# ScalarE makes the source one-hots of the strips in a four-network graph kernel

## The chip, the cores and the metric

The kernel runs on one core of one Trainium2 chip. Its time is the device time in microseconds (us) of one execution; where several runs are given, the median. The engines are TensorE (PE, with its weight loads shown apart as PEld), VectorE (DVE), ScalarE (ACT), GpSimd (POOL) and SyncE (SP). They run in parallel and wait for one another through counting semaphores; each takes its own instructions strictly in order.

## The reference

Four graph networks are applied one after another to 3125 nodes of 256 features, over 53125 edges sorted by target; behind each stands a residual sum and a layer norm.

```python
edge_index = jnp.stack([src, dst])
x = _layernorm(x + _L0_gnn_ref(x, edge_attr_64, src, dst, ...), axis=-1)   # attention
x = _layernorm(x + _L1_gnn_ref(x, edge_index, edge_weight, W, b), axis=-1)  # two hops
x = _layernorm(x + _L2_gnn_ref(x, edge_weight1, W, b, src, dst), axis=-1)   # SAGE
x = _layernorm(x + _L3_gnn_ref(x, W, b, src, dst), axis=-1)                 # three hops

# L1, each hop:
msg = jax.ops.segment_sum(norm[:, None] * h[src], dst, num_segments=N)
h = (1.0 - ALPHA) * msg + ALPHA * x
# L2:
msg = feat[src] * eweight
agg = jax.ops.segment_sum(msg, dst, num_segments=n)
# L3, each of three hops (no weight on the edges):
h = h * norm
h = jax.ops.segment_sum(h[src], dst, num_segments=n)
h = h * norm
```

The hops of the last network have no weight on an edge, so each is a product with one and the same matrix that counts the edges between two nodes.

## The kernel before, in words

The nodes are held in 25 blocks of 128, the edges in 416 tiles of 128, eight tiles making a group: 52 groups. After the attention pass (about the first 800 us) come three passes that gather: GCN1, GCN2 and SAGE (`GROUPED`), and then the three hops of the last network, which gather nothing.

A gathering pass runs over 26 iterations `i` of two groups each. For each tile GpSimd issues one indirect DMA (L834) that fetches the source rows into one of two slots of `gath`; so 416 of them a pass, 16 an iteration, and ahead of every second group a small copy of indices (L828). VectorE makes for each tile a one-hot of the targets times the edge weight (L1922); TensorE multiplies the rows by it (`group_sums`, L1394, 32 matrix products a group in two halves), and VectorE adds the sum to `acc` (L2013). GpSimd may reuse half a slot when TensorE has read it. Three iterations behind (`LAG`) the finished block of nodes is worked off: ScalarE stages it (L985, in SAGE L984 too), TensorE turns or multiplies it, VectorE scales it (`rows_step`), TensorE turns it back and ScalarE copies it (`turn_block`: L997, in SAGE L994), TensorE multiplies it by the layer's weights (L1458), VectorE makes the statistics, ScalarE the root (`roots`, L958), VectorE the norm (L2105), ScalarE the table row (L1028) or, in SAGE, two copies (L1033, L1034).

In GCN2 and SAGE (`BUILDS`) the matrix of counts is built beside it, in strips: two an iteration, 52 in GCN2 and 48 in SAGE. A strip `(i, k)` needs, for each of its two halves of four tiles, source one-hots `oh_src` (L2127: eight instructions, 128x128 each, comparing `iota_f` with a column of `src_lo`) and key one-hots `oh_key` (L2130: eight, 128x400 each). VectorE makes both in `strip_onehots`. TensorE multiplies them (`strip`, L1472) and ScalarE copies the result out of PSUM (`strip_copy`, L1045). The one-hots have two slots, so strip `s` may be prepared when strip `s-2` is done (`strip_done`). SyncE stores the strips' matrices.

The order of the work is written out by hand for each engine. ScalarE's functions are `early` for the first three iterations and `late` for the rest; there is no planner. TensorE's order in an iteration is: group 2i, the turn of block i-3, strip (i-1, 1), group 2i+1, the turn back and the product, strip (i, 0). VectorE's is: one-hots for group 2i+1, `strip_onehots(i, 0)`, sum of group 2i, rows of the block, one-hots for group 2i+2, `strip_onehots(i, 1)`, sum of group 2i+1, norm of the block.

Of the kernel before, what the change touches and what calls it, by code (L numbers as in the profile page):

```python
# [8 lines left out]
ALU = mybir.AluOpType  # L9
ACT = mybir.ActivationFunctionType  # L10
# [12 lines left out]
NG = -(-E // EG)  # L23
NG += NG % 2
EP = NG * EG
NT = NG * TG
# [20 lines left out]
ST = 4  # L47
# [9 lines left out]
PASS_NONE, PASS_VALUE, PASS_GCN1, PASS_GCN2, PASS_SAGE, PASS_SG1, PASS_SG2, PASS_SG3 = range(8)  # L57
# [4 lines left out]
BUILDS = [PASS_GCN2, PASS_SAGE]  # L62
# [7 lines left out]
def gnn_program(nc, a, out):  # L70
    ctx = ExitStack()
    with ctx:
# [27 lines left out]
        bias = sb("bias", [P, 4, D])  # L100
# [6 lines left out]
        src_lo = sb("src_lo", [P, NT])  # L107
# [11 lines left out]
        tile0_i = sb("tile0_i", [1, 2 * P], I32)  # L119
        iota_i = sb("iota_i", [P, P], I32)  # L120
        iota_f = sb("iota_f", [P, P])
# [38 lines left out]
        ONE = den_floor[:, HEADS:HEADS + 1]  # L160
# [59 lines left out]
        oh_src = [[t.bitcast(BF16).rearrange("p (t n) -> p t n", t=ST) for t in src_slots[2 * k:2 * k + 2]] for k in range(2)]  # L220
# [205 lines left out]
        def wait(eng, s, value):  # L426

            if not isinstance(value, int) or value > 0:
                eng.wait_ge(s, value)
# [429 lines left out]
        def _(act):  # L859
# [40 lines left out]
            def windows_path():  # L900
# [129 lines left out]
                def keep_y(b):  # L1030
# [3 lines left out]
                    nc.scalar.activation(h_rows[:, bass.ds(b, 1), :].rearrange("p a d -> p (a d)"), banks[:, B_TURN, UP], ACT.Copy,  # L1034
                                         scale=scale(NORM, b)).then_inc(u_ready, 1)

                def strip_copy(q, i, k):

                    n = BUILDS.index(q) * NG
                    act.wait_ge(strip_done, i * 2 + (n + k + 2))  # L1040

                    act.wait_ge(c_free, i // 2 + (BUILDS.index(q) * (NG // 4) + 1))
                    at = i % 2 * (2 * SW) + k * SW
                    for j, bank in enumerate(STRIP_BANKS):
                        last = nc.scalar.activation(c_build[:, :, bass.ds(at + j * KW, KW)],  # L1045
                                                    banks[:, bank, 0:SC].rearrange("p (c n) -> p c n", n=KW), ACT.Copy)
                    last.then_inc(strip_out, 1)
# [52 lines left out]
                for q in GROUPED:  # L1100
                    last_strips = strip_iterations(q) if q in BUILDS else 0

                    def early(i):
                        if not isinstance(i, int) or i:
                            strip_copy(q, i - 1, 1)
                        strip_copy(q, i, 0)

                    def late(i):
                        b = i - LAG
                        static = isinstance(i, int)  # L1110
                        stage_block(q, b)
                        if q in BUILDS and (not static or i <= last_strips):
                            strip_copy(q, i - 1, 1)
                        turn_block(q, b)
                        roots(q, b)
                        if q in BUILDS and (not static or i < last_strips):
                            strip_copy(q, i, 0)
                        finish_rows(q, b)
                        if q == PASS_SAGE and not (isinstance(b, int) and b == 0):
                            keep_y(b - 1)  # L1120

                    if q in BUILDS:
                        early(0)
                        with act.Fori(1, LAG) as i:
                            early(i)
                    peeled = LAG + 1 if q == PASS_SAGE else LAG
                    looped = last_strips - 1 if q in BUILDS else NG // 2
                    for i in range(LAG, peeled):
                        late(i)
                    with act.Fori(peeled, looped) as i:  # L1130
                        late(i)
                    for i in range(looped, NG // 2):
                        late(i)
                    for b in range(LOOPED, NB):
                        stage_block(q, b)
                        turn_block(q, b)
                        finish_block(q, b)
                        if q == PASS_SAGE:
                            keep_y(b - 1)
                    if q == PASS_SAGE:  # L1140
                        act.wait_ge(feat_turned, 1)
                        nc.scalar.activation(both_t[:, FC:2 * FC, :], banks[:, B_TURN, UP].rearrange("p (c n) -> p c n", c=FC), ACT.Copy
                                             ).then_inc(feat_copied, 1)
                        keep_y(NB - 1)
                    if last_strips == NG // 2:
                        strip_copy(q, NG // 2 - 1, 1)
                    if q == PASS_GCN1:
                        act.wait_ge(norm_ready, 1)
                        root(node[:, NORM2, :], node[:, OUTDEG, :], norm_root)
# [49 lines left out]
        def _(pe):  # L1199
# [90 lines left out]
            def windows_path():  # L1290
# [173 lines left out]
                def strip(q, i, k):  # L1464

                    n = BUILDS.index(q) * NG
                    pe.wait_ge(oh_strip, i * 2 + (n + k + 1))

                    pe.wait_ge(strip_out, i * 2 + (n + k + 1))
                    for j, bank in enumerate(STRIP_BANKS):  # L1470
                        for t in range(ST):
                            last = nc.tensor.matmul(banks[:, bank, 0:SC], oh_src[k][j][:, t, :], oh_key[k][:, j * ST + t, :],  # L1472
                                                    start=(t == 0), stop=(t == ST - 1))
                    last.then_inc(strip_done, 1)
# [137 lines left out]
        def _(dve):  # L1612
# [75 lines left out]
            V = nc.vector  # L1688
# [224 lines left out]
            def windows_path():  # L1913
# [200 lines left out]
                def strip_onehots(q, i, k):  # L2114

                    n = BUILDS.index(q) * NG
                    s = i * 2 + (n + k)
                    tile0 = [dve.value_load(tile0_i[0:1, bass.ds(s * 2 + j, 1)], min_val=0, max_val=NT - ST) for j in range(2)]

                    wait(dve, strip_done, s)  # L2120
                    for j in range(2):
                        last = V.scalar_tensor_tensor(key_tile[:, k, j * ST:(j + 1) * ST], dstrip[:, bass.ds(tile0[j], ST)],
                                                      strip_no[:, bass.ds(s * 2 + j, 1)], key1[:, bass.ds(tile0[j], ST)], ALU.is_equal, ALU.mult)
                    last.then_inc(key_done, 1)
                    for j in range(2):
                        for t in range(ST):
                            V.tensor_scalar(oh_src[k][j][:, t, :], iota_f[:, :], src_lo[:, bass.ds(tile0[j] + t, 1)], None, ALU.is_equal)  # L2127
                    dve.wait_ge(key_done, s + 1)
                    for t in range(2 * ST):
                        last = V.tensor_scalar(oh_key[k][:, t, :], key_iota, key_tile[:, k, t:t + 1], None, ALU.is_equal)  # L2130
                    last.then_inc(oh_strip, 1)
# [235 lines left out]
```

## Time and profile before

| What | Value |
|---|---|
| median of 3 runs | 3138.39 us (3123.34 to 3140.68) |
| the profiled execution | 3131.74 us, its span 3129.8 us |
| TensorE busy | 2392.8 us, 76% of the span |
| VectorE busy | 1961.7 us, 63% |
| GpSimd busy | 1682.8 us, 54% |
| ScalarE busy | 816.2 us, 26% |
| attention pass and what lies ahead of it | to about 800 us |
| GCN1 | about 800 to 1343 us |
| GCN2 | 1343 to 1917 us |
| SAGE | 1917 to about 2463 us |
| the last network | about 2488 us to the end |

The passes were told apart by the index copy with which GpSimd opens each of them. Busy shares are averages over stages that have different limits, so a share says little of what an engine holds up; what counts in a stage is whose work is never waited on by others and never waits itself.

### The profile page before, as it was taken

The page shows a single profiled execution, that of the slowest core. Times are in us where ns is not written, and L with a number is a line of the kernel's source. Part 1 is how long each engine was busy: PE and PEld are TensorE (multiplying, and loading weights), DVE is VectorE, ACT ScalarE, POOL GpSimd, SP SyncE. Part 2 cuts the span into 40 slices and gives each one's busy share as a digit, 9 for nine tenths or more (in the row PEclk, how much of TensorE's full clock was granted, in tenths as well). Part 3 has the DMA queues.
Part 4 walks back from the last instruction along what each step waited for, and adds up shares of the span by engine and source line. Part 5 has one row for each costly group of instructions (what it writes and reads, how often), then busy time and mean ns, then how long its engine had stood idle before and what let it go on. Part 6 is the DMA issues. An engine that isn't in the chain of part 4 may idle for free. (4 is left out here: it accounts for less than half of the span.)

```text
span 3129.8 us, 63626 instructions
## 1 busy us (share of the span) xinstructions
PE 2392.8 (76%) x17775; PEld 1893.2 (60%) x17775; DVE 1961.7 (63%) x5997; ACT 816.2 (26%) x1904; POOL 1682.8 (54%) x1779
## 2 busy tenths in 40 slices
PE   8788888887466556656667665677777699999998
PEld 6454444444455555545555554556666488888887
DVE  3688888886655555567888886788888421111222
ACT  3466676775000000001111111111111321111100
POOL 0677666661577777767777774777777300000000
PEclk9899999998677787778898887899989799999999
DMA  7898778772233333334444442443344222323332
GB/s 239 253 274 255 238 234 237 237 238 83 80 109 111 110 110 111 109 90 120 123 128 129 129 127 76 123 121 119 116 122 122 79 94 94 105 95 104 105 121 88
DMA packets 185889, 435.23 MB, mean 139 GB/s; under 512 B 43235, under 2 KB 89689, under 8 KB 185817
## 3 DMA queue, kind: packets, MB, share of 16 engines
q0 software_dynamic: 93184, 272.74, 29.7%
q1 hardware_dynamic: 89034, 158.35, 15.7%
q10 hardware_dynamic: 3600, 3.28, 0.3%
q8 instruction: 34, 0.56, 0.1%
q14 instruction: 37, 0.30, 0.0%
HBM read 390.51 MB, written 43.70 MB: 139 GB/s over the span
## 5 line engine op out<-in xcount | busy, mean ns | idle before, releaser
L834 POOL DMA_INDIRECT gath<-h_table,idx_slot x1248 | 1226.3, 983 | 371.4 <-issue 348.3
L1394 PE MATMUL banks<-onehot,gath 128*128 128x128 f32 x4992 | 799.6, 327 | 561.8 <-DMA gath<-h_table,idx_slot 531.9
L1394 PEld LDWEIGHTS banks<-onehot,gath 128*128 128x128 f32 x4992 | 741.9, 235 | 626.1 <-DMA gath<-h_table,idx_slot 472.7
L1597 PE MATMUL banks<-gath,misc 128*128 128x256 bf16 x1875 | 515.4, 275 | 0.0
L1597 PE MATMUL banks<-acc,misc 128*128 128x256 bf16 x2500 | 417.8, 276 | 8.6 <-DVE gath L2277 3.2
L2130 DVE TENSOR_SCALAR gath<-w_qkv 128x400 bf16<-128x400 f32 x800 | 281.5, 422 | 0.0
L1597 PEld LDWEIGHTS banks<-acc,misc 128*128 128x128 bf16 x2500 | 243.4, 98 | 49.0 <-DVE gath L2277 13.6
L832 POOL DMA_INDIRECT rh<-kv_table,idx_slot x208 | 216.9, 1043 | 99.0 <-issue 53.8
L832 POOL DMA_INDIRECT gath<-kv_table,idx_slot x208 | 213.4, 1026 | 95.1 <-issue 58.5
L1922 DVE TENSOR_SCALAR onehot<-iota_f,rel,ew_pad 128x128 f32<-128x128 f32 x832 | 225.0, 358 | 33.2 <-DVE x_rows L2105 19.0
L2013 DVE TENSOR_TENSOR acc<-acc,banks 128x256 f32 x156 | 64.7, 415 | 272.5 <-PE banks L1394 263.5
L2051 DVE SCALAR_TENSOR_TENSOR x_rows<-banks,node,x_rows 128x256 f32 (+1 forms) x50 | 24.2, 484 | 299.3 <-ACTq L1187 299.3
L1597 PE MATMUL banks<-rh,misc 128*128 128x256 bf16 x1250 | 204.7, 273 | 0.0
L1045 ACT ACTIVATE misc<-banks 128x400 f32 (+1 forms) x200 | 89.8, 500 | 424.1 <-PE banks L1472 418.0
L1597 PEld LDWEIGHTS banks<-gath,misc 128*128 128x128 bf16 x1875 | 185.0, 99 | 22.7
L1298 PE MATMUL banks<-w_qkv,w 64*128 64x512 f32 x424 | 153.7, 659 | 19.9 <-ACT onehot L927 12.8
L958 ACT ACTIVATE std<-mv,eps 128x1 f32<-128x1 f32 x75 | 22.1, 295 | 493.1 <-DVE mv L2084 493.1
L927 ACT ACTIVATE onehot<-banks,b1c 128x512 f32<-128x512 f32 x212 | 133.0, 678 | 11.8 <-PE banks L1298 11.7
L2127 DVE TENSOR_SCALAR gath<-iota_f,src_lo 128x128 bf16<-128x128 f32 x600 | 131.0, 303 | 0.3 <-issue 0.2
L1597 PEld LDWEIGHTS banks<-rh,misc 128*128 128x128 bf16 x1250 | 122.3, 98 | 14.1
L1936 DVE TENSOR_REDUCE rh<-prod 128x32 f32<-128x1024 f32 x104 | 126.9, 1220 | 3.6
L1472 PE MATMUL banks<-gath 128*128 128x400 bf16 x600 | 128.6, 354 | 0.0
(239 smaller groups left out, 3400.2 us busy)
## 6 DMA issues: line engine op xcount, KB each, us to landing
misc<-counts SPq DMA_DIRECT2D x75, 800.0 KB, 4.3
counts<-misc SPq DMA_DIRECT2D x25, 800.0 KB, 3.8
gath<-h_table,idx_slot POOLq DMA_INDIRECT x1248
rh<-in_dst_rows SPq DMA_DIRECT2D x106, 128.0 KB
w_qkv<-in_ef_t SPq DMA_DIRECT2D x106, 128.0 KB
q_win<-q_table SPq DMA_DIRECT2D x210, 64.0 KB
rh<-mask_dram SPq DMA_DIRECT2D x424, 8.0 KB
kv_table<-onehot SPq DMA_DIRECT2D x25, 256.0 KB, 2.2
```

The costliest lines, as they stand in the source:

```text
L832: pool.indirect_dma_start(ring[m][:, t, :], None, source, row_index).then_inc(ring_in[m][t // HALF], 16)
L834: pool.indirect_dma_start(row_slot[:, k, t, :], None, source, row_index).then_inc(gath_done[k][t // HALF], 16)
L927: nc.scalar.activation(hid[:, u, :], banks[:, HID_BANK + half, :], ACT.Relu, bias=b1c[:, c:c + 1]).then_inc(hid_evac, 1)
L1045: last = nc.scalar.activation(c_build[:, :, bass.ds(at + j * KW, KW)], banks[:, bank, 0:SC].rearrange("p (c n) -> p c n", n=KW), ACT.Copy)
L1298: nc.tensor.matmul(banks[:, HID_BANK + half, :], w1[half * FE:(half + 1) * FE, c * P:(c + 1) * P], ef[half * FE:(half + 1) * FE, k, :], st ...
L1394: last = nc.tensor.matmul(banks[:, 3 * k + c, 0:P], row_slot[:, k, t, c * P:(c + 1) * P], onehot[:, k, t, :], start=(t == 0), stop=(t == T ...
L1472: last = nc.tensor.matmul(banks[:, bank, 0:SC], oh_src[k][j][:, t, :], oh_key[k][:, j * ST + t, :], start=(t == 0), stop=(t == ST - 1))
L1597: last = nc.tensor.matmul(banks[:, slot, 0:D], c_slot[:, slot, c, :], parts[n % 2][j][:, c, :], start=(c == 0 and j == 0), stop=(c == NB - ...
L1922: last = nc.vector.tensor_scalar(onehot[:, k, t, :], iota_f[:, :], r, w[:, bass.ds(g * TG + t, 1)], ALU.is_equal, ALU.mult)
L1936: V.tensor_reduce(s_ring[:, at:at + HALF * HEADS], prod_half.rearrange("p t (h d) -> p (t h) d", h=HEADS), AX.X, ALU.add).then_inc(red_don ...
L2127: V.tensor_scalar(oh_src[k][j][:, t, :], iota_f[:, :], src_lo[:, bass.ds(tile0[j] + t, 1)], None, ALU.is_equal)
L2130: last = V.tensor_scalar(oh_key[k][:, t, :], key_iota, key_tile[:, k, t:t + 1], None, ALU.is_equal)
```

## The change

The eight source one-hots of a strip move from VectorE to ScalarE. ScalarE has no comparison: `src_onehots` makes a 0/1 mask in two steps, `abs(src_lo - iota)` for each tile (eight Abs activations of 128x128, bf16), a wait for its own results on `src_far`, and `relu(1 - that)` on four tiles at once (two Relu activations of 128x512, bf16). TensorE's strip waits for the new semaphore `src_ready` besides `oh_strip`. `src_far` and `src_ready` were declared before and unused.

In ScalarE's order one call stands behind the block's staging and one behind `strip_copy(i-1, 1)`. In SAGE the turned copy stands right behind the first of them; in GCN2 it stays behind the second. The loop over `late` also takes in one iteration that was written out singly.

```diff
+                def src_onehots(q, i, k):
+
+                    n = BUILDS.index(q) * NG
+                    calls = i * 2 + (n + k)
+                    tile0 = [act.value_load(tile0_i[0:1, bass.ds(calls * 2 + j, 1)], min_val=0, max_val=NT - ST) for j in range(2)]
+                    wait(act, strip_done, calls)
+                    for j in range(2):
+                        for t in range(ST):
+                            last = nc.scalar.activation(oh_src[k][j][:, t, :], iota_f[:, :], ACT.Abs, scale=-1.0,
+                                                        bias=src_lo[:, bass.ds(tile0[j] + t, 1)])
+                    last.then_inc(src_far, 1)
+                    act.wait_ge(src_far, calls + 1)
+                    for j in range(2):
+                        last = nc.scalar.activation(oh_src[k][j], oh_src[k][j], ACT.Relu, scale=-1.0, bias=ONE)
+                    last.then_inc(src_ready, 1)
...
                     def early(i):
                         if not isinstance(i, int) or i:
                             strip_copy(q, i - 1, 1)
+                        src_onehots(q, i, 0)
+                        src_onehots(q, i, 1)
                         strip_copy(q, i, 0)
...
                         stage_block(q, b)
+                        if building:
+                            src_onehots(q, i, 0)
+                        if q == PASS_SAGE:
+                            turn_block(q, b)
                         if q in BUILDS and (not static or i <= last_strips):
                             strip_copy(q, i - 1, 1)
-                        turn_block(q, b)
+                        if building:
+                            src_onehots(q, i, 1)
+                        if q != PASS_SAGE:
+                            turn_block(q, b)
                         roots(q, b)
...
-                    looped = last_strips - 1 if q in BUILDS else NG // 2
+                    looped = last_strips if q in BUILDS else NG // 2
...
                     pe.wait_ge(oh_strip, i * 2 + (n + k + 1))
+                    pe.wait_ge(src_ready, i * 2 + (n + k + 1))
...
                     last.then_inc(key_done, 1)
-                    for j in range(2):
-                        for t in range(ST):
-                            V.tensor_scalar(oh_src[k][j][:, t, :], iota_f[:, :], src_lo[:, bass.ds(tile0[j] + t, 1)], None, ALU.is_equal)
                     dve.wait_ge(key_done, s + 1)
```

ScalarE, the body of the loop over `late` in GCN2, before. `acc` to `stage` is the staging (L985), `banks` to `misc` the strip copy (L1045).

```order
L985 ACTIVATE stage<-acc 128x256
L1040 ISA
L1042 ISA
L1045 ISA
L1045 ACTIVATE misc<-banks 128x25x16
...
L991 REGISTER_ALU
L997 ACTIVATE turned<-banks 128x256
L958 ACTIVATE std<-mv,eps 128x1
```

The same place after the change (line numbers are those of the changed kernel; the strip copy is L1061).

```order
L985 ACTIVATE stage<-acc 128x256
...
L1045 ACTIVATE gath<-iota_f,src_lo 128x128
...
L1050 ACTIVATE gath<-gath,den_floor 128x512 x2
...
L1061 ACTIVATE misc<-banks 128x25x16
...
L1045 ACTIVATE prod<-iota_f,src_lo 128x128
...
L1050 ACTIVATE gath<-gath,den_floor 128x512
L1050 ACTIVATE prod<-prod,den_floor 128x512
L991 REGISTER_ALU
L997 ACTIVATE turned<-banks 128x256
L958 ACTIVATE std<-mv,eps 128x1
```

Between the staging and the turned copy there now stand two calls, each with two register loads from memory, eight Abs and two Relu, one of them ahead of the strip copy and one behind it.

ScalarE, the loop over `late` in SAGE, after the change. L994 is the turned copy, which stood behind the strip copy before.

```order
L985 ACTIVATE stage<-acc 128x256
...
L1050 ACTIVATE gath<-gath,den_floor 128x512 x2
L991 REGISTER_ALU
L994 ACTIVATE prod<-banks 128x512
...
L1061 ACTIVATE misc<-banks 128x25x16
...
L1050 ACTIVATE prod<-prod,den_floor 128x512
L1009 REGISTER_ALU
L958 ACTIVATE std<-mv,eps 128x1
```

The turned copy has moved past the strip copy but stands behind the first call; the second call stands ahead of the root.

VectorE, `strip_onehots` for a first strip in a loop, before: the two key products (L2122), then the source one-hots, then the key one-hots (L2130).

```order
L2122 SCALAR_TENSOR_TENSOR w_qkv<-w_qkv 128x4
L2127 REGISTER_ALU
L2127 TENSOR_SCALAR gath<-iota_f,src_lo 128x128
...
L2130 TENSOR_SCALAR gath<-w_qkv 128x400 x8
```

And after it (L2149 and L2154 are the former L2122 and L2130).

```order
L2149 SCALAR_TENSOR_TENSOR w_qkv<-w_qkv 128x4
...
L2149 SCALAR_TENSOR_TENSOR w_qkv<-w_qkv 128x4
L2154 TENSOR_SCALAR gath<-w_qkv 128x400 x8
```

The key one-hots now follow directly on the products that they read. Nothing else on VectorE, and nothing on GpSimd or SyncE, has another place.

## Rows read from the trace of the kernel before

**Rows 1.** The page, part 1: busy time and share of each engine.

```profile
PE 2392.8 (76%) x17775; PEld 1893.2 (60%) x17775; DVE 1961.7 (63%) x5997; ACT 816.2 (26%) x1904; POOL 1682.8 (54%) x1779
```

**Rows 2.** Waits of GpSimd in GCN2: line, releaser, us in total, times, longest.

```profile
POOL gath L834 <- issue: 118.1, 388, 0.3
```

**Rows 3.** The same in SAGE.

```profile
POOL gath L834 <- issue: 116.0, 381, 0.3
...
POOL gath L834 <- PE banks L1394: 2.7, 9, 0.3
```

**Rows 4.** Index copies of GpSimd in GCN1, GCN2, SAGE: count, ns, first and last start.

```profile
L828 POOL COPY idx_slot<-src_i x26: 203/208/444, 816.7 to 1323.9; 128x16 int32 x26
...
L828 POOL COPY idx_slot<-src_i x26: 202/213/305, 1359.5 to 1883.3; 128x16 int32 x26
...
L828 POOL COPY idx_slot<-src_i x26: 202/234/360, 1935.2 to 2453.9; 128x16 int32 x26
```

**Rows 5.** Gathers in GCN1 and GCN2, VectorE's L2002 in GCN1: ns min/median/max.

```profile
L834 POOL DMA_INDIRECT gath<-h_table,idx_slot x416: 942/949/1123, 801.7 to 1328.3; - x139
...
L834 POOL DMA_INDIRECT gath<-h_table,idx_slot x416: 945/949/3496, 1344.4 to 1887.5; - x139
...
L2002 DVE TENSOR_SCALAR prod<-iota_f,src_lo x416: 266/274/526, 812.1 to 1317.9; 128x128 bf16<-128x128 f32 x139
```

**Rows 6.** Timeline of an iteration in GCN2: start, us, instruction, [idle before, releaser].

```profile
1607.46 2.05 PE L1394 MATMUL banks<-onehot,gath 128*128 128x128 f32 x16 [1.29 <-DMA gath<-h_table,idx_slot]
...
1610.44 0.42 ACT L985 ACTIVATE stage<-acc 128x256 f32 x1
...
1615.23 0.90 ACT L1045 ACTIVATE misc<-banks 128x400 f32 x2 [4.38 <-PE banks L1472]
...
1619.98 0.95 POOL L834 DMA_INDIRECT gath<-h_table,idx_slot  x1 [0.30 <-issue]
...
1622.69 0.48 DVE L2122 SCALAR_TENSOR_TENSOR w_qkv<-w_qkv 128x4 f32 x2 [0.47 <-issue]
...
1624.76 0.38 ACT L997 ACTIVATE turned<-banks 128x256 f32<-128x256 f32 x1 [8.63 <-PE banks L1435]
```

**Rows 7.** Stretches of GCN2 and SAGE: busy of PE, PEld, DVE, ACT, POOL.

```profile
1389.00:1900.00 511.00, 350.04 (x2128) 290.81 (x2128) 411.18 (x1478) 76.40 (x191) 386.03 (x408) 0.87 0.41 124
1960.00:2425.00 465.00, 334.97 (x2120) 282.87 (x2121) 382.10 (x1371) 80.38 (x210) 358.55 (x382) 0.92 0.40 121
```

**Rows 8.** Timeline of ScalarE in the attention pass: a like two-step one-hot.

```profile
601.12 0.69 ACT L911 ACTIVATE rh<-iota_f,strip_rel 128x128 f32<-128x128 f32 x2 [0.38 <-issue]
601.85 0.72 ACT L916 ACTIVATE rh<-rh,den_floor 128x512 f32<-128x512 f32 x1
```

**Rows 9.** Groups of ScalarE by form, attention pass: count, busy us, mean ns.

```profile
L911 ACT ACTIVATE rh<-iota_f,strip_rel 128x128 f32<-128x128 f32 x106 | 36.6, 392 | 18.0 <-PE banks L1380 17.2 <-issue 0.8
```

**Rows 10.** The page, part 5: costliest groups, VectorE's L2127.

```profile
L2127 DVE TENSOR_SCALAR gath<-iota_f,src_lo 128x128 bf16<-128x128 f32 x600 | 131.0, 303 | 0.3 <-issue 0.2
```

**Rows 11.** Timeline of ScalarE in an iteration of SAGE.

```profile
2119.83 0.44 ACT L985 ACTIVATE stage<-acc 128x256 f32 x1
...
2126.21 0.60 ACT L994 ACTIVATE prod<-banks 128x512 f32<-128x512 f32 x1
...
2136.77 0.29 ACT L958 ACTIVATE std<-mv,eps 128x1 f32<-128x1 f32 x1 [9.96 <-DVE mv L2084]
```

**Rows 12.** Timeline of gathers beside VectorE's L2130 in GCN2 and SAGE.

```profile
1363.64 3.50 POOL L834 DMA_INDIRECT gath<-h_table,idx_slot  x1 [0.30 <-issue]
...
1624.71 2.77 DVE L2130 TENSOR_SCALAR gath<-w_qkv 128x400 bf16<-128x400 f32 x8
1624.98 0.96 POOL L834 DMA_INDIRECT gath<-h_table,idx_slot  x1 [0.30 <-issue]
...
1937.86 2.77 DVE L2130 TENSOR_SCALAR gath<-w_qkv 128x400 bf16<-128x400 f32 x8
1938.13 3.32 POOL L834 DMA_INDIRECT gath<-h_table,idx_slot  x1 [0.30 <-issue]
```

More of the change, by code:

```diff
@@ L1110, in late @@
                         static = isinstance(i, int)
+                        building = q in BUILDS and (not static or i < last_strips)
                         stage_block(q, b)
+                        if building:
+                            src_onehots(q, i, 0)
+                        if q == PASS_SAGE:
+                            turn_block(q, b)
                         if q in BUILDS and (not static or i <= last_strips):
                             strip_copy(q, i - 1, 1)
-                        turn_block(q, b)
+                        if building:
+                            src_onehots(q, i, 1)
+                        if q != PASS_SAGE:
+                            turn_block(q, b)
                         roots(q, b)
-                        if q in BUILDS and (not static or i < last_strips):
+                        if building:
                             strip_copy(q, i, 0)
```

## The prediction

> **What bounds the kernel now.** Read first the busy shares [rows 1]: no engine is full, TensorE stands at 76%, VectorE at 63%, ScalarE at 26%. That mixes stages, so go to the two stages that the change touches, GCN2 and SAGE, and ask there who waits. The view of GpSimd's waits answers it. In GCN2 388 of its 416 gathers were preceded by "issue" alone, 118.1 us in all, never over 0.3 us [rows 2]; in SAGE 381, and the nine put down to TensorE are 0.3 us as well [rows 3], the same gap as without a wait. GpSimd issues one gather after another and waits for nobody, while TensorE waits for rows to land [rows 6]. Each gather takes 0.95 us [rows 5] and 0.3 us of gap, 1.25 us; sixteen make 20.0 us an iteration. The index copies, one an iteration, give the real pace: (1323.9 - 816.7)/25 = 20.29 us in GCN1, (1883.3 - 1359.5)/25 = 20.95 us in GCN2, (2453.9 - 1935.2)/25 = 20.75 us in SAGE [rows 4]. So both stages are bound by GpSimd's issue.
>
> How far off the path are the others? Half a slot that TensorE reads from 1607.46 to 1609.51 is filled again by the gather at 1619.98 [rows 6]: TensorE, and whoever holds it up, may come some 10 us later before a gather waits. Busy per iteration, from the two stretches [rows 7]: VectorE 411.18/511 x 20.95 = 16.9 us and 382.10/465 x 20.75 = 17.1 us; ScalarE 76.40/511 x 20.95 = 3.1 us and 80.38/465 x 20.75 = 3.6 us.
>
> **What VectorE gives up.** 100 strips of eight instructions, 800. At 131.0 us for 600 [rows 10], 0.218 us each when back to back, that is 175 us of VectorE, 1.7 us a strip, 3.5 us an iteration: 17 falls to 13.5 us. All of it lies beside GpSimd's issue, and what is late next is the same gather as before. Worth on the path: 0.
>
> **What ScalarE takes on.** No row has this instruction, but the attention pass makes one-hots in the same two steps with the same kinds of operand. Two Abs of 128x128 together take 0.69 us, one alone 0.392 us on the mean [rows 8, 9], so each further one costs 0.69 - 0.39 = 0.30 us. Eight: 0.39 + 7 x 0.30 = 2.5 us. The step from Abs to Relu costs 0.04 us (601.81 to 601.85) and a Relu of 128x512 0.72 us [rows 8]: two, 1.44 us. The two register loads show on VectorE as 0.47 us of "issue" ahead of L2122 [rows 6]; I take 0.5. A call is then 4.5 us, two an iteration 9.0 us, and ScalarE goes to 12.1 us in GCN2 and 12.6 in SAGE, of 20.9. Ends of the call: 3.9 us if the register loads hide, 0.5 + 8 x 0.39 + 1.44 = 5.1 us if nothing overlaps. Over the run ScalarE's busy time rises by about 100 x 3.9 = 390 us, for 175 us taken from VectorE. The price is paid in idle time.
>
> **Who stands behind these calls.** ScalarE is in order, so each call delays what follows. In GCN2 the first begins after the staging, 1610.44 + 0.42 = 1610.86, and its slot has been free since the strip before the last, so it ends near 1615.4; the strip copy was at 1615.23 because TensorE was not ready earlier [rows 6]. It slips by 0.2 us. Copy until 1616.3, second call until 1620.8, turned copy at 1624.76 as before: 3.9 us to spare. All waits between staging and turned copy together leave 13.9 - 0.9 = 13.0 us for 9.0 us of calls, so each may be 1.4 times longer; beyond that come the 10 us of TensorE's slack. In SAGE the first call runs from 2120.3 to 2124.8, the turned copy behind it (2126.21 before, now about 2124.8), strip copy, second call to about 2131; the root that VectorE waits for stood at 2136.77 [rows 11]: over 5 us to spare. So the moved turned copy is worth 0 on the path: it frees TensorE's product earlier than that is wanted. In the first three iterations of each stage both calls stand together, 9.0 us, ahead of a strip product that follows two halves of a group later; at worst 1 or 2 us late, inside the 10 us. The ends of the stages, where GpSimd is through and the chain is serial, have no call in SAGE, whose strips end two iterations earlier, and in GCN2's last iteration the same 3.9 us to spare. The wait on src_ready costs TensorE nothing while ScalarE is ahead by this much. The removed peeled iteration: 0.
>
> **What may move on GpSimd itself.** GCN2 and SAGE are slower than GCN1 by 0.66 and 0.46 us an iteration, (0.66 + 0.46) x 25 = 28 us in all. The longest gather shows where: 1.12 us in GCN1, 3.50 us in GCN2 [rows 5]. Six gathers in the two stages take over 2 us (3.50, 2.06, 3.18, 3.18, 3.33, 3.32; the first and the last stand in the rows). Each coincides with the burst of key one-hots, L2130, and ends near its end: 1938.13 + 3.32 against 1937.86 + 2.77 [rows 12]. They cost 18.6 - 6 x 0.95 = 12.9 us, 2.15 us each. It is a matter of phase: the gather at 1624.98 starts 0.27 us into a burst, like that at 1938.13, and takes 0.96 us [rows 12]. L2130 stays. The form that goes, 128x128 to bf16 out of iota_f, is in GCN1 too, 416 times as L2002, and no gather there passed 1.12 us [rows 5]. So its removal frees nothing on GpSimd by itself, but the bursts start some 1.5 us earlier in VectorE's order, and the lot of which gather meets one is drawn anew: between 0 and 12 caught, -12.9 to +12.9 us. I take five caught instead of six, since the gather at 1363.64 began while the source one-hots still ran and only then met L2130: -2.2 us.
>
> The Trainium skill, SBUF — State Buffer, section "Who interferes with whom", has it that a VectorE instruction in a two-port mode and a GpSimd instruction exclude each other, the second waiting until the first is through, and that ScalarE never takes part in this. By that rule taking 800 such instructions off VectorE should quicken the gathers; the rows bear it out for L2130, and GCN1 speaks against it for the short form.
>
> **Sum.** 3131.74 us (its span 3129.8) - 2.2 = 3129.5 us. The profiled execution is 6.7 us under the median of the runs shown, 3138.39; a comparison will go by medians, so the forecast is 3138.39 - 2.2 = 3136 us. 0.5%, or 16 us, is about what a measurement of this kernel can tell from no change.
>
> **Rivals.**
>
> (a) Slower: more bursts catch a gather. Place: L2130 in GCN2 and SAGE; price: 2.15 us each. For it: the bursts are tied to the rate of the gathers through TensorE, so a bad phase can repeat. Against it: in the trace the phase wanders, and only 6 of 100 are caught. It decides from 14 caught (8 more, 17 us). With 25 of 100 caught, 19 x 2.15 = 41 us: 3179 us.
>
> (b) Faster: GpSimd gets the pace of GCN1 in both stages, because the long gathers need both forms back to back. For it: the one at 1363.64. Against it: GCN1's L2002, and the other five, which began in L2130 alone. -28 us: 3110 us.
>
> (c) Slower: ScalarE becomes the bound. It decides when 3.1 us and two calls pass 20.95 us, at 8.9 us a call; twice my 4.5. At 10 us a call, (23.1 - 20.95) x 50 = 108 us: 3246 us. Against it: the nearest rows give at most 5.1 us.
>
> **Chances.** Forecast 0.78, (a) 0.10, (b) 0.09, (c) 0.03. The forecast's own range is 0 to 12 caught, 3125 to 3151 us; leaving out half of (a) and (b) on each side I widen it to 3119 and 3155. Faster by over 0.5%: 0.09, (b). Slower: (a) and (c), 0.13. Within: 0.78.
>
> **What would show it.** VectorE's busy time near 1787 us and ScalarE's near 1205 us; the pace of the index copies between 20.3 and 21.5 us in both stages; GpSimd's gathers still preceded by 0.3 us of issue; the eight Abs in about 2.5 us; the turned copy and the root released by TensorE and VectorE, not by ScalarE's own queue; gathers over 2 us still beside the key one-hots. I am wrong if GpSimd waits for TensorE, if TensorE waits for src_ready in the loops, or if the count of long gathers leaves 0 to 12.

## The result: faster by half a per cent, and the profile after

The changed kernel takes 3114.71 us (median of 9 runs, 3112.72 to 3119.01), the kernel before 3132.74 us (9 runs beside it, 3123.34 to 3140.68): ratio 0.9948, interval 0.9933 to 0.9963. That is some 16 us less by the ratio and 18.0 us by the medians, and under the predicted range of 3119 to 3155 us. The profiled execution took 3116.68 us, its span is 3114.8 us; before 3131.74 and 3129.8 us.

The page of the kernel after, part 1, stands against [rows 1]:

```profile
PE 2389.6 (77%) x17775; PEld 1895.4 (61%) x17775; DVE 1818.4 (58%) x5197; ACT 1192.4 (38%) x2905; POOL 1669.3 (54%) x1779
```

VectorE gave up 143 us and ScalarE took on 376 us. GpSimd, in whose program nothing was changed, is busy 13.5 us less. Its waits in GCN2 and then in SAGE (line, releaser, us, times, longest), the counterpart of [rows 2, 3]:

```profile
POOL gath L834 <- issue: 116.6, 383, 0.3
...
POOL gath L834 <- issue: 115.3, 379, 0.3
...
POOL gath L834 <- PE banks L1420: 3.3, 11, 0.3
```

The bound has not moved: GpSimd still issues gather on gather. What is new is how long a gather takes. The gathers in GCN2, the gathers in SAGE and the index copies in both (ns min/median/max, first to last start) answer [rows 4, 5]:

```profile
L834 POOL DMA_INDIRECT gath<-h_table,idx_slot x416: 942/946/1127, 1349.5 to 1881.1; - x139
...
L834 POOL DMA_INDIRECT gath<-h_table,idx_slot x416: 942/946/1195, 1911.7 to 2444.6; - x139
...
L828 POOL COPY idx_slot<-src_i x26: 201/239/333, 1364.5 to 1876.9; 128x16 int32 x26
...
L828 POOL COPY idx_slot<-src_i x26: 201/236/252, 1926.7 to 2440.5; 128x16 int32 x26
```

The longest gather was 3496 ns in GCN2 and is 1127 ns. The pace is (1876.9 - 1364.5)/25 = 20.50 us in GCN2 and (2440.5 - 1926.7)/25 = 20.55 us in SAGE, from 20.95 and 20.75. Call a gather's time over 0.95 us its excess. Over the 832 gathers of the two stages the excess was 36.5 us before (the sum of each gather's time less 0.95 us; 12.9 us of it in the six gathers over 2 us) and is 19.3 us: 17.2 us less, against a profiled execution that is 15.1 us shorter. By stages: 10.9 us less excess in GCN2 and 6.3 us in SAGE, while from first index copy to last gather GCN2 lost 11.5 us of 544.3 and SAGE 7.2 us of 541.3. So the gain is long gathers that are gone (12.9 us), and a little of the mild excess (4.3 us).

From an iteration of the kernel after, in GCN2 (timeline; start, us, instruction, [idle before, releaser]):

```profile
1587.17 2.45 ACT L1045 ACTIVATE gath<-iota_f,src_lo 128x128 bf16<-128x128 f32 x8 [1.00 <-issue]
1588.71 0.55 DVE L2149 SCALAR_TENSOR_TENSOR w_qkv<-w_qkv 128x4 f32 x2 [0.61 <-issue]
1589.29 2.90 DVE L2154 TENSOR_SCALAR gath<-w_qkv 128x400 bf16<-128x400 f32 x8
1589.64 1.33 ACT L1050 ACTIVATE gath<-gath,den_floor 128x512 bf16<-128x512 bf16 x2
1590.04 0.97 POOL L834 DMA_INDIRECT gath<-h_table,idx_slot  x1 [0.16 <-POOL idx_slot L828]
...
1600.09 0.38 ACT L997 ACTIVATE turned<-banks 128x256 f32<-128x256 f32 x1 [4.50 <-PE banks L1461]
```

Two things are to be seen. ScalarE has time: the turned copy waits 4.50 us for TensorE. And VectorE's key products end at 1588.71 + 0.55 = 1589.26, the key one-hots start at 1589.29: between them VectorE waits for its own result (`key_done`), and the wait now opens a gap. Before, the source one-hots stood between, and the key one-hots started while the last source one-hot still ran (VectorE in GCN2, before; its key one-hots start at 1624.71 [rows 12]):

```profile
1623.91 0.88 DVE L2127 TENSOR_SCALAR prod<-iota_f,src_lo 128x128 bf16<-128x128 f32 x4
```

In all 100 strips the key one-hots started 0.07 to 0.23 us ahead of the end of the work before them; in the kernel after, 0.035 us behind it. The experiments show that the wait which opens that small gap gives the whole gain without ScalarE's part (e8).

### The profile page after: what moved, and what is told of

The parts are those of the page before. It is cut to its first block and busy times, and to the rows that moved or that the text cites. A ratio compares the mean times of both kernels' runs of the same rounds, so it can differ in the third digit from the quotient of the medians.

```text
span 3114.8 us, 64689 instructions
## 1 busy us (share of the span) xinstructions
PE 2389.6 (77%) x17775; PEld 1895.4 (61%) x17775; DVE 1818.4 (58%) x5197; ACT 1192.4 (38%) x2905; POOL 1669.3 (54%) x1779
## 3 DMA queue, kind: packets, MB, share of 16 engines
q1 hardware_dynamic: 89034, 158.35, 15.6%
## 5 line engine op out<-in xcount | busy, mean ns | idle before, releaser
L834 POOL DMA_INDIRECT gath<-h_table,idx_slot x1248 | 1207.3, 967 | 371.2 <-issue 345.3
L2154 DVE TENSOR_SCALAR gath<-w_qkv 128x400 bf16<-128x400 f32 x800 | 284.5, 427 | 3.5
L1045 ACT ACTIVATE gath<-iota_f,src_lo 128x128 bf16<-128x128 f32 x600 | 186.1, 388 | 53.1 <-issue 52.6
L2078 DVE SCALAR_TENSOR_TENSOR x_rows<-banks,node,x_rows 128x256 f32 (+1 forms) x50 | 24.2, 484 | 296.2 <-ACTq L1213 296.2
L1324 PE MATMUL banks<-w_qkv,w 64*128 64x512 f32 x424 | 156.0, 668 | 23.3 <-ACT onehot L927 16.5
L1061 ACT ACTIVATE misc<-banks 128x400 f32 (+1 forms) x200 | 89.5, 499 | 158.8 <-PE banks L1499 157.1
L1185 ACT ACTIVATE tab_row<-banks,node 128x256 f32<-128x256 f32 x50 | 23.7, 474 | 282.9 <-PE banks L1624 282.9
```

Of the source, the lines that this page charges most:

```text
L834: pool.indirect_dma_start(row_slot[:, k, t, :], None, source, row_index).then_inc(gath_done[k][t // HALF], 16)
L1045: last = nc.scalar.activation(oh_src[k][j][:, t, :], iota_f[:, :], ACT.Abs, scale=-1.0, bias=src_lo[:, bass.ds(tile0[j] + t, 1)])
L1324: nc.tensor.matmul(banks[:, HID_BANK + half, :], w1[half * FE:(half + 1) * FE, c * P:(c + 1) * P], ef[half * FE:(half + 1) * FE, k, :], st ...
```

## The experiments

"Excess" is that of the 832 gathers of GCN2 and SAGE, "long" the number over 1.9 us. Each ratio is to the kernel before, run beside it. That partner's median differs from set to set: 3137.62 us beside e1 to e4, 3135.62 beside e5 to e8, 3146.33 beside e9 to e12, 3132.37 beside e13 to e15. The intervals don't hold this difference, so a few tenths of a per cent between ratios of different sets say nothing.

| Kernel | ratio, interval | profiled us | excess us | long |
|---|---|---|---|---|
| before | 1 | 3131.74 | 36.5 | 6 |
| after | 0.9948 (0.9933 to 0.9963) | 3116.68 | 19.3 | 0 |
| e1 | 0.9939 (0.9916 to 0.9963) | 3120.20 | 21.9 | 0 |
| e2 | 1.0490 (1.0454 to 1.0526) | 3310.69 | 213.5 | 74 |
| e3 | 1.0145 (1.0118 to 1.0171) | 3188.49 | 86.0 | 0 |
| e4 | 1.0007 (0.9986 to 1.0028) | 3137.93 | 43.6 | 11 |
| e5 | 0.9935 (0.9921 to 0.9950) | 3117.45 | 19.9 | 0 |
| e6 | 1.0411 (1.0379 to 1.0443) | 3260.18 | 162.3 | 63 |
| e7 | 1.0034 (1.0021 to 1.0048) | 3150.50 | 50.3 | 0 |
| e8 | 0.9947 (0.9933 to 0.9960) | 3114.94 | 22.8 | 0 |
| e9 | 0.9926 (0.9905 to 0.9946) | 3118.75 | 24.6 | 1 |
| e10 | 0.9891 (0.9872 to 0.9909) | 3114.99 | 16.5 | 0 |
| e11 | 0.9909 (0.9891 to 0.9928) | 3119.27 | 23.6 | 0 |
| e12 | 0.9961 (0.9945 to 0.9977) | 3135.89 | 24.2 | 0 |
| e13 | 0.9971 (0.9954 to 0.9988) | 3124.11 | 29.4 | 3 |
| e14 | 0.9938 (0.9926 to 0.9951) | 3109.60 | 18.4 | 0 |
| e15 | 0.9928 (0.9916 to 0.9940) | 3114.30 | 17.4 | 0 |

Beside the first trace of the kernel before, the profiled time follows the excess within 5 us (e2: +179.0 us with +177.0; e6: +128.4 with +125.8; e13: -7.6 with -7.1), except in e3 (+56.8 with +49.5) and in e12, which is told of below.

**e4, the kernel before again.** No edit.

> The kernel before unchanged, for a second trace of it. Theory 'phase' with chance, and 'back to back': again 3 to 9 gathers over 2 us, at other places than in the first trace, each beside a key burst, and the time of the execution near 3115 us plus 2.15 us for each. If the six places are the same, the order of the program and not chance sets them.

Eleven long gathers instead of six. Three stand within 0.15 us of where they stood (the first at 1363.50 us), the others elsewhere: a lot is drawn in each execution. But all 17 of the two traces end at one of two distances from the start of the key one-hots: 3.60 us (0.82 us behind their end) or 2.90 us, wherever the gather began, from 0.69 us ahead to 0.85 us behind. The nine that began 0.23 to 0.45 us behind that start end at 3.60 us, the eight that began earlier or later at 2.90 us. In the kernel before [rows 12] 1938.13 + 3.32 = 1941.45 is 3.59 us behind 1937.86. A gather that is caught is let go at a point of VectorE's work.

**e1, source one-hots ahead of the key products.** Of the kernel before; the wait for `key_done` then stands between the source and the key one-hots, nothing goes to ScalarE.

```diff
 for j in range(2):
+    for t in range(ST):
+        V.tensor_scalar(oh_src[k][j][:, t, :], iota_f[:, :], ..., ALU.is_equal)
+for j in range(2):
     last = V.scalar_tensor_tensor(key_tile[:, k, ...
...
 last.then_inc(key_done, 1)
-for j in range(2):
-    for t in range(ST):
-        V.tensor_scalar(oh_src[k][j][:, t, :], iota_f[:, :], ..., ALU.is_equal)
 dve.wait_ge(key_done, s + 1)
```

> Kernel before, VectorE makes the source one-hots as before, but ahead of the two key products, so that these and their wait (some 0.6 us) lie between the source burst and the key burst. The work is the same. Theory 'back to back' (a gather is held for a whole key burst only where the key burst follows without a gap on the source burst): no gather over 2 us, index copies at 20.5 to 20.6 us an iteration, time 0.3 to 0.6% under before. Theory 'amount' (any fast one-source work of VectorE raises the odds): 4 to 8 long gathers, time within 0.2% of before. Theory 'phase' (only where in a burst a gather starts counts): the bursts have other phases, 0 to 12 long gathers, any count.

No long gather, and the time of the changed kernel, with VectorE as busy as before (1964.6 us against 1961.7).

**e2, source one-hots with two inputs in SBUF,** on VectorE as before.

```diff
-V.tensor_scalar(oh_src..., iota_f[:, :], src_lo..., None, ALU.is_equal)
+V.scalar_tensor_tensor(oh_src..., iota_f[:, :], src_lo..., key_iota[:, 0:P], ALU.is_equal, ALU.min)
```

> Kernel before, VectorE makes the source one-hots in the same place, but as a product of two tensors (is_equal, then min with a tensor of values from 1 up), which runs at one element a cycle: about 0.27 us instead of 0.21 each, 0.5 us more a strip. ScalarE does nothing more. If what counted was that the fast form went from VectorE ('back to back' and 'amount'): no long gather, 0.3 to 0.6% under before. If the relief of VectorE counted: as before, or 0.1% slower. Theory 'phase': shifted by 0.5 us, a count between 0 and 12.

74 long gathers, and 4.9% slower: all three theories in the expectation are missed. The unbroken row ahead of the key one-hots is longer (2.18 us instead of 1.69, medians), and more gathers are caught; all 74 end 3.60 or 3.61 us behind the start of the key one-hots. Of the gathers that began 0.1 to 0.5 us behind that start, 35 of 39 were held in e2, 4 of 26 before, and none of 37 in the kernel after. So it matters where in the row a gather starts, but only where work stands unbroken ahead. The form changed with the length, so this run alone doesn't say which of the two did it.

**e3, key one-hots with two inputs in SBUF,** of the changed kernel.

```diff
-last = V.tensor_scalar(oh_key..., key_iota, key_tile..., None, ALU.is_equal)
+last = V.scalar_tensor_tensor(oh_key..., key_iota, key_tile..., key_iota, ALU.is_equal, ALU.min)
```

> Kernel after, with the key one-hots too made from two tensors, at one element a cycle: 8 x (0.55 - 0.35) = 1.7 us more of VectorE a strip, 3.3 us an iteration, 16.8 of 20.5 us busy. If the fast form is what stretches gathers: the 1.03 to 1.10 us ones beside the key burst go to 0.95, index copies at 20.2 to 20.3 us, 10 to 14 us under after, about 3102 us. If two inputs from memory hold GpSimd up as well, or VectorE comes too late: no faster than after, 3115 us or more.

No gather is held, but most that run beside are stretched (timeline of e3, GCN2), and the hoped-for 0.95 us does not come:

```profile
1614.46 4.45 DVE L2154 SCALAR_TENSOR_TENSOR gath<-w_qkv 128x400 bf16<-128x400 f32 x8
1614.68 1.23 POOL L834 DMA_INDIRECT gath<-h_table,idx_slot  x1 [0.30 <-issue]
1616.21 1.33 POOL L834 DMA_INDIRECT gath<-h_table,idx_slot  x1 [0.30 <-issue]
1617.85 1.34 POOL L834 DMA_INDIRECT gath<-h_table,idx_slot  x1 [0.30 <-issue]
```

So there are two effects, a mild stretch and a hold, and this form makes the first worse. The Trainium skill, "SBUF — State Buffer", section "Who interferes with whom", has it that a VectorE instruction with two inputs in SBUF contends with a GpSimd instruction that reads SBUF; a gather reads its indices there, and the trace agrees in that the gathers wholly inside this row take 1.28 us in the median (0.94 to 1.38), against 1.03 us (0.94 to 1.13) beside the one-input form in GCN2 of the changed kernel. That the second input is the cause is not shown: e7 below stretches them to 1.19 us with one tensor input.

**e5, SAGE's turned copy behind the second call,** of the changed kernel.

```diff
-if q == PASS_SAGE:
-    turn_block(q, b)
...
-if q != PASS_SAGE:
-    turn_block(q, b)
+turn_block(q, b)
```

> Kernel after with one part undone: in SAGE the turned copy stands behind the second call of source one-hots again, as in GCN2. By the prediction TensorE has some 10 us to spare there, so nothing changes: 0 to 0.1% from after, no gather over 2 us. If the place of the turned copy was part of the gain: SAGE slower by 0.2 us or more an iteration, 5 us or more above after.

Pace in SAGE 20.53 us against 20.55: the place of the turned copy is worth nothing.

**e6 and e7, a second operand.** e6 of the kernel before, in the source one-hots; e7 of the changed kernel, in the key one-hots.

```diff
-V.tensor_scalar(..., None, ALU.is_equal)
+V.tensor_scalar(..., ONE, ALU.is_equal, ALU.mult)
```

> Kernel before, VectorE makes the source one-hots in the same place in the form of L1922, with two scalar operands (is_equal, then times one), which takes 0.06 us more each and beside which gathers run at 0.95 us. If it is two fast bursts back to back that catch a gather: no long gather, 0.4 to 0.7% under before. If any unbroken work of VectorE ahead of the key burst does it: as many long gathers as before or more, 0 to 5% slower than before.

> Kernel after with the key one-hots in the form with two scalar operands, 8 x 0.2 = 1.7 us more of VectorE a strip. If the fast form alone stretches the gathers beside the key burst: they fall from 1.03 to 1.10 us to 0.95, index copies at 20.2 to 20.3 us, 8 to 14 us under after (about 3103 us, ratio 0.990). If VectorE is then late for TensorE, or two scalars do not change it: after's time or more.

I had taken it that this form would run slowly and leave GpSimd alone. It does neither: it costs 0.06 us more an instruction (in a row, 0.256 us from start to start against 0.196 for 128x128; 0.398 against 0.338 for 128x400). In e6 the row ahead of the key one-hots is then 0.45 us longer, and 63 gathers are long; 38 of them end at 3.6 us, 25 at 2.9 to 3.0. In e7, where the key one-hots follow a gap, the longest gather is 1.29 us, but those wholly inside the row take 1.19 us in the median, the excess goes from 19.3 to 50.3 us, and the kernel is some 31 us slower than the changed one. A long gather in e6 (timeline):

```profile
1366.25 1.10 DVE L2127 TENSOR_SCALAR prod<-iota_f,src_lo,den_floor 128x128 bf16<-128x128 f32 x4
1367.28 2.78 DVE L2130 TENSOR_SCALAR gath<-w_qkv 128x400 bf16<-128x400 f32 x8
1367.45 3.42 POOL L834 DMA_INDIRECT gath<-h_table,idx_slot  x1 [0.30 <-issue]
```

1367.45 + 3.42 = 1370.87 is 3.59 us behind 1367.28, the distance of the kernel before.

**e8, one wait and nothing else,** of the kernel before: the test of the gap.

```diff
+            last = V.tensor_scalar(oh_src[k][j][:, t, :], ...)
+    last.then_inc(src_far, 1)
+    dve.wait_ge(src_far, s + 1)
```

> Kernel before with one addition: VectorE waits for its last source one-hot before it starts the key one-hots, a gap of some 0.1 to 0.2 us in a burst of sixteen. Nothing is moved and ScalarE does nothing more. Theory 'back to back' (a gather is caught when the key burst follows without a gap): no gather over 2 us, 20.5 to 20.6 us an iteration, 0.4 to 0.7% under before. Theory 'order' (the two key products between are what helps) or 'relief of VectorE': as before, 5 to 12 long gathers, within 0.2%.

0.9947, where the whole change gives 0.9948. The kernel before (timeline, GCN2), and then e8:

```profile
1494.74 0.95 DVE L2127 TENSOR_SCALAR prod<-iota_f,src_lo 128x128 bf16<-128x128 f32 x4
1495.52 2.79 DVE L2130 TENSOR_SCALAR gath<-w_qkv 128x400 bf16<-128x400 f32 x8
1495.94 3.18 POOL L834 DMA_INDIRECT gath<-h_table,idx_slot  x1 [0.30 <-issue]
```

```profile
1604.56 1.69 DVE L2127 TENSOR_SCALAR gath<-iota_f,src_lo 128x128 bf16<-128x128 f32 x8
1605.67 1.00 POOL L834 DMA_INDIRECT gath<-h_table,idx_slot  x1 [0.30 <-issue]
1606.28 2.94 DVE L2132 TENSOR_SCALAR gath<-w_qkv 128x400 bf16<-128x400 f32 x8
1606.97 1.04 POOL L834 DMA_INDIRECT gath<-h_table,idx_slot  x1 [0.30 <-issue]
```

Before, the key one-hots start 0.17 us ahead of the end of the source one-hots (1495.52 against 1494.74 + 0.95). In e8 the source one-hots end at 1606.25 and the key one-hots start at 1606.28. VectorE does all its old work, stands idle for 0.03 us, and no gather is held. The gap is 0.035 us in all 100 strips of e8.

**e12, the same wait in e6,** and **e11, key one-hots first,** of the kernel before, then the source one-hots, with no wait between them.

```diff
# e12, on top of e6
+    last.then_inc(src_far, 1)
+    dve.wait_ge(src_far, s + 1)
# e11
+dve.wait_ge(key_done, s + 1)
+for t in range(2 * ST):
+    V.tensor_scalar(oh_key[k][:, t, :], ..., ALU.is_equal)
 for j in range(2):
     for t in range(ST):
         ... V.tensor_scalar(oh_src[k][j][:, t, :], ..., ALU.is_equal)
-dve.wait_ge(key_done, s + 1)
-for t in range(2 * ST):
-    last = V.tensor_scalar(oh_key[k][:, t, :], ..., ALU.is_equal)
```

> The kernel with source one-hots in two-scalar form, 3259 us, with the one wait added between source and key one-hots. If the missing gap caught the gathers there too: none over 2 us, and 0.5 us more of VectorE a strip costs nothing: 3115 to 3120 us. If the two-scalar form itself was the cost: 3250 us or more.

> Kernel before with the order turned round: key one-hots first, behind their wait, then the source one-hots without a gap. Theory 'boundary': a gather can be caught where the source burst begins and is held to its end, 1.65 us instead of 2.78 behind the boundary: gathers of 1.5 to 2.5 us, as many or fewer, 0 to 0.4% under before. If only the key form behind other work holds a gather: none over 1.3 us, 0.4 to 0.6% under before. If the whole unbroken run of sixteen holds it: gathers up to 5 us, slower than before.

e12 goes from 63 long gathers to none, so it is the gap and not the form. But the expected 3115 to 3120 us is missed: its median, 3134.32 us, is 15.6 us above that of e11, which ran beside it and has nearly the same excess; the largest piece is the turn from GCN2 to SAGE. There GpSimd's first index copy waited, in e12 and then in the kernel after:

```profile
1929.58 0.19 POOL L846 COPY idx_slot<-src_i 128x16 int32<-128x16 int32 x1 [40.59 <-SPq L476]
```

```profile
L846 POOL COPY idx_slot<-src_i 128x16 int32<-128x16 int32 x1 | 0.2, 193 | 28.4 <-SPq L476 28.4
```

12.2 us more (e11: 28.4 us too). The longer VectorE work alone doesn't do it, as e6 has the same instructions and waits 28.2 us there. What differs is that GpSimd runs at full pace: in e12 VectorE's key products of an iteration's first strip began 13 us behind that iteration's first gather in the fifth iteration of GCN2 and 27 to 29 us behind it in the last five, while in the kernel before, e6, e8 and e11 the distance stays at 11 to 15 us. VectorE falls back by some 0.7 us an iteration, and at the end of the stage this has to be made up. So one more us of VectorE an iteration is more than it has to spare at a pace of 20.6 us. In e11 the key one-hots follow the gap and the row is as long as before, 16 instructions, with no long gather. So the length of the row alone doesn't decide; what stands ahead of the key one-hots does too.

**e9 and e10, the gap elsewhere.** e9 of the kernel before, a wait after the fourth source one-hot; e10 of the changed kernel, a wait after the fourth key one-hot.

```diff
# e9
+                        if j == 0:
+                            ins.then_inc(src_far, 1)
+                            dve.wait_ge(src_far, s + 1)
# e10
+                        if t == ST - 1:
+                            last.then_inc(key_pair, 1)
+                            dve.wait_ge(key_pair, s + 1)
```

> Kernel before with VectorE's wait for itself in the middle of the source one-hots, after the fourth of eight; the last four and the eight key one-hots still follow without a gap. Theory 'boundary' (what counts is that the key burst follows on work without a gap, whatever its length): as before, 4 to 12 long gathers, within 0.2%. Theory 'length' (the unbroken run of sixteen must be long): few or no long gathers, 0.3 to 0.6% under before.

> Kernel after with a wait of VectorE for itself in the middle of the key one-hots. If what is left beside the key burst (1.03 to 1.08 us instead of 0.95) comes from unbroken work, those gathers get shorter: 3 to 10 us under after, about 3108 us. If each instruction costs it by itself: after's time within 0.1%, no gather over 2 us.

e9 leaves an unbroken row of 12 that runs from source to key one-hots, and has one long gather, 2.51 us. A theory that the border between the two forms must be broken falls: shortening the row ahead of it was nearly enough. e10 had the lowest ratio of all, 0.9891, in the set where the kernel before took 3146.33 us.

**e13, the gap behind the place where gathers are caught:** the edit of e10 in the kernel before, where the row ahead of the wait is again 8 + 4 = 12. **e14 and e15:** the changed kernel and e10 again, in one set with e13.

> The kernel before, with one more wait of VectorE for itself, after the fourth of the eight key one-hots; the source one-hots stand unbroken ahead of the first four (12 in a row), the last four follow the wait. Theory 'a gather is held until the unbroken row of VectorE work ends': the gathers that are caught are caught at the start of the key one-hots as before, but are let go at the wait, so the long ones take about 1.4 + 0.8 = 2.2 us or less and none takes 3.3 us; fewer than the 6 to 11 of before, 0 to 4; time 0.995 of before. Rival 'the time is fixed at 3.3 us whatever VectorE does': gathers of 3.2 to 3.5 us stay. Rival 'a gap ahead of the key one-hots is what counts': as before, 6 to 11 long gathers of 3.3 us, ratio 1.00.

> The changed kernel, unchanged, as a partner on the same chip for the next one: 0.995 of before, no gather over 2 us, excess of the gathers over 0.95 us about 9 to 10 us in GCN2 and in SAGE.

> The changed kernel with one more wait of VectorE for itself in the middle of the key one-hots. Theory 'a gather that meets a broken row is only stretched a little, and a shorter row stretches it less': 1 to 3 us under the changed kernel, ratio to before 0.994. Rival 'the earlier 0.989 was this kernel's own': 0.989 to 0.991, over 10 us under the changed kernel, on the same chip. Rival 'no difference': equal within the intervals.

e13, timeline in SAGE, beside [rows 12], where the gather too started 0.27 us into the key one-hots and took 3.32 us:

```profile
1922.75 1.83 DVE L2127 TENSOR_SCALAR gath<-iota_f,src_lo 128x128 bf16<-128x128 f32 x8
1923.52 0.94 POOL L834 DMA_INDIRECT gath<-h_table,idx_slot  x1 [0.30 <-issue]
1924.50 3.10 DVE L2130 TENSOR_SCALAR gath<-w_qkv 128x400 bf16<-128x400 f32 x8
1924.77 1.98 POOL L834 DMA_INDIRECT gath<-h_table,idx_slot  x1 [0.30 <-issue]
```

It is let go 1924.77 + 1.98 - 1924.50 = 2.25 us behind the start instead of 3.60. Seven gathers over 1.4 us were caught in e13, about as many as before, and their ends lie at 2.25 us (three) and 1.55 us (four), where they lay at 3.60 and 2.90. Both distances are shorter by 1.35 us, and the four key one-hots behind the wait start 0.338 us apart, 4 x 0.338 = 1.35 us. The gather is held until VectorE's unbroken row ends (it lands 0.82 or 0.12 us behind the row's end in both kernels), and the wait ends it. Against the expectation, which had 0 to 4 caught, as many were caught as before: this wait shortens the hold and doesn't prevent it. The cost of the seven is 12.5 - 7 x 0.95 = 5.8 us instead of 12.9 us for six.

e14 and e15 take 3113.96 us and 3110.74 us, and their intervals overlap: the 0.9891 of e10, and with it the 0.9909 of e11, came from a slower kernel before in that set, not from a faster kernel (e10 took 3113.12 us, e15 3110.74). No version here is shown to beat the changed kernel; e8, which leaves ScalarE alone, equals it.

## Why the prediction was wrong, step by step

**GpSimd's issue bounds both stages:** right. 383 and 379 gathers after issue alone, and a time that follows their excess.

**VectorE's relief is worth 0:** right, and shown by e8 and e1, which have the gain without it. Its size: VectorE's busy time fell by 143 us, not 175. The source one-hots had covered 170 us, 18 us of them under their neighbours' time at both ends; the other 9 us are not accounted for. e12 sets a limit to the 0. The prediction read VectorE's room from its busy time, 17 of 20.9 us; with 1 us more an iteration VectorE already falls behind, so much less than 4 us was free.

**ScalarE's call at 4.5 us, hidden:** right. The eight Abs took 2.45 us (forecast 2.5), the two Relu 1.33 (1.44); with 1.00 us of issue ahead (0.5) the first call shown took 4.8 us. ScalarE's busy time is 1192.4 us (forecast near 1205); the turned copy shown waited 4.50 us for TensorE (3.9 to spare), and no wait of TensorE for `src_ready` shows.

**The moved turned copy is worth 0:** right, e5.

**What may move on GpSimd: five long gathers instead of six, -2.2 us.** This step failed. The prediction took the long gathers for a lot of phase whose cause, the key one-hots, stays, and said of the short form that "its removal frees nothing on GpSimd by itself". None was left. Two inferences were bad. First, that GCN1's L2002 causes no long gather was held against the short form; but there was no row of key one-hots behind it, and the hold takes the one behind the other. Second, "the other five, which began in L2130 alone", counted only what ran while the gather ran. What VectorE had done without a pause until then was part of the condition. It stood in the trace: L2130 at 1624.71 starts before the L2127 ahead of it has ended, at 1623.91 + 0.88 = 1624.79. The phase argument has its counter-case in the kernel after: gathers that start 0.34 to 0.41 us into the key one-hots (as the caught ones at 0.42 did) take 0.95 us.

**Rival (b), 3110 us at a chance of 0.09,** was nearest, and its mechanism is the one found: both forms back to back. Its price of 28 us was too high by the mild stretch, which stays: the excess in GCN2 and SAGE is 8.9 and 10.4 us, in GCN1 4.0 us, and the pace 20.5 us, not 20.29. The term that was mis-sized is the one of the long gathers: 12.9 us instead of 2.2, and 4.3 us of mild excess that the prediction didn't have. 12.9 + 4.3 = 17.2 us, where the medians differ by 18.0 us. A second thing moved the time, and it was chance: the sum started from a median of three runs, 3138.39 us, and the kernel before took 3132.74 us in nine, 5.7 us less.

**Of the signs named ahead,** the pace, the eight Abs and the releasers of the gathers and roots came as said. The turned copy is released by TensorE in GCN2; in SAGE 11 of 25 waited for nothing but ScalarE's own order (22 of 25 before), which by e5 costs nothing. VectorE's busy time, 1818.4 us, lies over the 1787 named, and "gathers over 2 us still beside the key one-hots" did not come.

The Trainium skill, "SBUF — State Buffer", section "Who interferes with whom", says that between VectorE in a two-port mode and GpSimd the later one is blocked for the whole instruction, whichever was issued first. The prediction let the row on GCN1 overrule it for the short form. The runs agree with the block in kind (gathers held to a fixed point of VectorE's work), but here it lasted for a row of eight instructions, 0.338 us from start to start, and the gather landed 3.60 us behind the first of them; where a wait stood ahead of those eight, gathers in their midst took 0.94 to 1.14 us (kernel after, both stages).

## What stays open

Why a row that follows a gap lets gathers through, and why a row in the order key, source (e11) does so too, no run tells. All that the runs show is the dose: 1.69 us of source one-hots unbroken ahead of the key one-hots held 6 to 11 gathers, 0.87 us (e9) held one, nothing held none, and 2.1 to 2.2 us (e2, e6) held 63 to 74. Each count is from one execution, and in e2 and e6 the form changed with the length. What sets the mild stretch, which is the excess that is left, is open too. Whether work ahead that doesn't write bf16 one-hots would do the same was not tried.

## What to carry to other kernels

Where GpSimd's issue of indirect DMAs bounds a stage, look at the longest gather, not the median, and measure its end from the start of VectorE's work beside it: a fixed distance is a hold. Then look at what stands ahead on VectorE without a gap; one wait of VectorE for its own last result, 0.03 us, may be worth as much as moving the work to another engine (here 0.5% either way). Before work is added to an engine, compare its distance from the engine that sets the pace over a whole stage: busy time alone hid that VectorE had less than 1 us an iteration to spare. When a cause looks like chance of phase, ask whether the same phase without the cause's neighbour still does it before pricing it as a lot.

## What the runs showed of the hardware that was not expected

- A wait of an engine for its own result, hardly longer than no wait, ends the hold on another engine: 63 long gathers to none (e6 to e12), and a held gather let go 1.35 us earlier (e13).
- A second scalar operand in the one-hot costs 0.06 us an instruction at both sizes (from start to start 0.196 to 0.256 us at 128x128, 0.338 to 0.398 us at 128x400).
- Behind a gap, key one-hots with two inputs from SBUF (e3) or with a second scalar (e7) stretch the gathers inside the row to 1.28 and 1.19 us in the median, but hold none.
